# Pass one of a two-layer block: context's transforms as split products, with double buffers and another order on ScalarE

### What is the reference?

```python
def _autocorrelation(Q, K, V):          # 8 heads, L = 64
    qf = jnp.fft.fft(q, axis=2)
    kf = jnp.fft.fft(k, axis=2)
    corr = jnp.fft.ifft(qf * jnp.conj(kf), axis=2).real
    topk = int(C * np.log(L))           # 8
    w, idx = jax.lax.top_k(corr.transpose(0, 1, 3, 2), topk)
    w = jax.nn.softmax(w, axis=-1)
    pos = jnp.arange(L)[:, None]
    out = jnp.zeros_like(v)
    for i in range(topk):
        g = jnp.minimum(idx[:, :, None, :, i] + pos, L - 1)
        out = out + w[:, :, None, :, i] * jnp.take_along_axis(v, g, axis=2)
...
x = x + _L0_xattn_ref(_layernorm(x, axis=-1), ctx_4096, ctx_4096)
x = x + _L0_ffn_ref(_layernorm(x, axis=-1), lora_A, lora_B, W, bias, lora_weights)
x = x + _L1_xattn_ref(_layernorm(x, axis=-1), ctx_4096, ctx_4096, Wq, bq, ...)
x = x + _L1_ffn_ref(_layernorm(x, axis=-1), gate_w, up_w, down_w, ...)
```

### Which lines change?

- `transform` of context (K and V) becomes `context`: three products of fp32r halves, for both batches, in place of one f32 product for each.
- The halves of the constants are made once. Those of context are made in each round: the high part on ScalarE, the rest on VectorE (`first_context`), into two pairs of tiles in turn (`c_h, c_l` and `x_h, x_l`).
- x has two input buffers. Its statistics and its normaliser run a round earlier (`i + 4` where they ran at `i + 3`); context is loaded a round earlier too, once its halves are made.
- On ScalarE xn1 comes ahead of the turned weights, `layer_out` is that of `i - 2` and comes after xn1, and `second_norm` comes after the exponential.
- The adapter sums on VectorE are spread over rounds -2 and -1.
- The up weight is staged in eight pieces of 128x512 where it had four of 128x1024.

```diff
@@ tiles
+        x_ins = [x_in, one("x_in_odd", [P, D])]
+        dft_h, dft_l = one("dft_h", [P, 2 * P], F32R), one("dft_l", [P, 2 * P], F32R)
+        halves = ((c_h, c_l), (x_h, x_l))
@@ pieces
-        for n in range(DC):
-            PIECES.append(([(stage[(n + 1) % 2][:], up_v[:, n, :])], up_h, up_l, n))
-        FIRST_UP = 5
+        for n in range(2 * DC):
+            PIECES.append(([(stage[(n + 1) % 2][:, 0:D], up_v[:, n // 2, D * (n % 2):D * (n % 2 + 1)])], up_h, up_l, n))
+        FIRST_UP, MERGE_TURN = 5, 9
@@ SyncE
+            sp.dma_start(x_ins[1][:], rows(x_rows, 1)).then_inc(S["x_odd_loaded"], 16)
...
-                t = i + 3
-                if live(t) and t > 0:
-                    sp.wait_ge(S["v_ps"], t)
-                    sp.dma_start(ctx_t[:], rows(ctx_rows, t)).then_inc(S["ctx_loaded"], 16)
...
+                t = i + 5
+                if live(t):
+                    sp.wait_ge(S["xn1_s"], t - 1)
+                    sp.dma_start(x_ins[t % 2][:], rows(x_rows, t)).then_inc(x_loaded[t % 2], 16)
                 t = i + 4
                 if live(t):
-                    sp.wait_ge(S["xn1_s"], t)
-                    sp.dma_start(x_in[:], rows(x_rows, t)).then_inc(S["x_loaded"], 16)
+                    sp.wait_ge(S["c1_lo"], t)
+                    sp.dma_start(ctx_t[:], rows(ctx_rows, t)).then_inc(S["ctx_loaded"], 16)
@@ ScalarE
+            def first_context(t):
+                if live(t):
+                    act.wait_ge(S["ctx_loaded"], 16 * (t + 1))
+                    wait(act, S["v_ps"], t - 1)
+                    act.activation(halves[t % 2][0][:], ctx_t[:], ACT.Copy).then_inc(S["c1_hi"], 1)
+
+            act.wait_ge(S["dft_loaded"], 16)
+            act.activation(dft_h[:], dft[:, K0:W0], ACT.Copy).then_inc(S["dft_hi"], 1)
+            first_context(0)
...
+                t = i + 3
+                if t > 0:
+                    first_context(t)
+                if live(t):
+                    act.wait_ge(S["nb1_s"], t + 1)
+                    wait(act, S["q_ps"], t)
+                    act.activation(xn1[:], x_ins[t % 2][:], ACT.Identity, bias=nb1[:], scale=rs1[:]).then_inc(S["xn1_s"], 1)
+                layer_out(i - 2)
...
-                if i < LAST:
-                    second_norm(i)
                 t = i + 2
                 if live(t):
...
                     act.activation(weight[:], weight[:], ACT.Exp).then_inc(S["exp_s"], 1)
-                t = i + 3
-                if live(t):
-                    act.wait_ge(S["nb1_s"], t + 1)
-                    wait(act, S["q_ps"], t)
-                    act.activation(xn1[:], x_in[:], ACT.Identity, bias=nb1[:], scale=rs1[:]).then_inc(S["xn1_s"], 1)
+                if i < LAST:
+                    second_norm(i)
...
-                if i < LAST:
-                    layer_out(i - 1)
@@ GpSimd
+            normaliser(0, mv1, va1, rs1, nm1, nb1, 1)
...
-                t = i + 3
+                t = i + 4
                 if live(t):
                     wait(pool, S["xn1_s"], t)
                     normaliser(t, mv1, va1, rs1, nm1, nb1, 1)
@@ VectorE
+            def first_context(t):
+                if live(t):
+                    dve.wait_ge(S["c1_hi"], t + 1)
+                    wait(dve, S["v_ps"], t - 1)
+                    high, low = halves[t % 2]
+                    dve.tensor_tensor(low[:], ctx_t[:], high[:].bitcast(F32), ALU.subtract).then_inc(S["c1_lo"], 1)
+
+            first_stats(0)
+            dve.wait_ge(S["dft_hi"], 1)
+            dve.tensor_tensor(dft_l[:], dft[:, K0:W0], dft_h[:].bitcast(F32), ALU.subtract).then_inc(S["dft_lo"], 1)
+            first_context(0)
...
+                if i == -1:
+                    lora_sum(1)
+                    lora_sum(2)
...
+                if i == -1:
+                    lora_sum(3)
...
+                first_stats(i + 4)
...
+                if i + 3 > 0:
+                    first_context(i + 3)
@@ TensorE
+            def context(out_ps, col, t):
+
+                high, low = halves[t % 2]
+                products = ((dft_h, high), (dft_h, low), (dft_l, high))
+                for n, (w, m) in enumerate(products):
+                    for b in range(2):
+                        k = slice(SEQ * b, SEQ * (b + 1))
+                        last = pe.matmul(out_ps[:, D * b:D * (b + 1)], w[k, col - K0:col - K0 + P], m[k, :],
+                                         start=(n == 0), stop=(n == len(products) - 1))
+                return last
...
-                    pe.wait_ge(S["ctx_loaded"], 16 * (t + 1))
+                    pe.wait_ge(S["c1_lo"], t + 1)
                     wait(pe, S["vsw_s"], t)
-                    transform(ps_b, K0, ctx_t).then_inc(S["k_ps"], 1)
+                    context(ps_b, K0, t).then_inc(S["k_ps"], 1)
...
-                    transform(ps_b, V0, ctx_t).then_inc(S["v_ps"], 1)
+                    context(ps_b, V0, t).then_inc(S["v_ps"], 1)
```

More of the change, by code:

```diff
@@ L249, in build @@
             stage_hi stage_lo
-            nm1_s nb1_s nm2_s nb2_s x_loaded ctx_loaded res_loaded bn1_s mv1_s va1_s rs1_s xn1_s
+            dft_hi dft_lo c1_hi c1_lo nm1_s nb1_s nm2_s nb2_s x_loaded x_odd_loaded ctx_loaded res_loaded bn1_s mv1_s va1_s rs1_s xn1_s
             q_ps qf_s k_ps prod_s v_ps vf_s vsw_s corr_ps tops_s shift_s exp_s rep_s sum_s inv_s sub_s wgt_s
@@ L255, in build @@
         x2_stored = (S["x2_stored"], S["x2_odd_stored"])
+        x_loaded = (S["x_loaded"], S["x_odd_loaded"])
         block = ctx.enter_context(nc.Block())
@@ L360, in build, with staged @@
             PIECES.append(([(two[1 - n], wo_v[:, 2 * n:2 * n + 2, :])], wo_h, wo_l, n))
-        for n in range(DC):
-            PIECES.append(([(stage[(n + 1) % 2][:], up_v[:, n, :])], up_h, up_l, n))
-        FIRST_UP = 5
+        for n in range(2 * DC):
+            PIECES.append(([(stage[(n + 1) % 2][:, 0:D], up_v[:, n // 2, D * (n % 2):D * (n % 2 + 1)])], up_h, up_l, n))
+        FIRST_UP, MERGE_TURN = 5, 9
+        def staged(n, tile):
+            width = PIECE if n < FIRST_UP else D
+            return cols(tile, PIECES[n][3], width), width
         stage_in = (S["stage_in"], S["stage_odd_in"])
@@ L410, in body @@
                     sp.dma_start(x_res[:], rows(x_rows, t)).then_inc(S["res_loaded"], 16)
-                t = i + 3
-                if live(t) and t > 0:
-                    sp.wait_ge(S["v_ps"], t)
-                    sp.dma_start(ctx_t[:], rows(ctx_rows, t)).then_inc(S["ctx_loaded"], 16)
                 if early(i, 1):
                     load2(1)
+                t = i + 5
+                if live(t):
+                    sp.wait_ge(S["xn1_s"], t - 1)
+                    sp.dma_start(x_ins[t % 2][:], rows(x_rows, t)).then_inc(x_loaded[t % 2], 16)
                 t = i + 4
                 if live(t):
-                    sp.wait_ge(S["xn1_s"], t)
-                    sp.dma_start(x_in[:], rows(x_rows, t)).then_inc(S["x_loaded"], 16)
-                if i == len(PIECES):
+                    sp.wait_ge(S["c1_lo"], t)
+                    sp.dma_start(ctx_t[:], rows(ctx_rows, t)).then_inc(S["ctx_loaded"], 16)
+                if i == MERGE_TURN:
                     sp.dma_start(ex_t[:], expert_t.rearrange("(c p) n -> p c n", p=P)).then_inc(S["merge_in"], 16)
@@ L570, in body @@
                 if n is not None:
-                    hi, part = PIECES[n][1], PIECES[n][3]
+                    high, width = staged(n, PIECES[n][1])
                     act.wait_ge(stage_in[n % 2], LANDED[n])
@@ L575, in body @@
                         act.wait_ge(S["gate_split"], 2)
-                    act.activation(cols(hi, part, PIECE), stage[n % 2][:], ACT.Copy).then_inc(S["stage_hi"], 1)
+                    act.activation(high, stage[n % 2][:, 0:width], ACT.Copy).then_inc(S["stage_hi"], 1)
+                t = i + 3
[6 more added lines that the diff above has]
+                layer_out(i - 2)
                 if early(i):
@@ L818, in body @@
                 if n is not None:
-                    hi, lo, part = PIECES[n][1:]
+                    high, width = staged(n, PIECES[n][1])
+                    low, width = staged(n, PIECES[n][2])
                     pool.wait_ge(S["stage_hi"], n + 1)
-                    pool.tensor_tensor(cols(lo, part, PIECE), stage[n % 2][:], cols(hi, part, PIECE).bitcast(F32), ALU.subtract
+                    pool.tensor_tensor(low, stage[n % 2][:, 0:width], high.bitcast(F32), ALU.subtract
                                        ).then_inc(S["stage_lo"], 1)
@@ L965, in queries, with first_stats, lora_sum @@
                                       ).then_inc(S["q_s"], 1)
+            def first_stats(t):
+                if live(t):
+                    dve.wait_ge(x_loaded[t % 2], 16 * (t // 2 + 1))
+                    wait(dve, S["mv1_s"], t)
+                    dve.bn_stats(bn1[:], x_ins[t % 2][:]).then_inc(S["bn1_s"], 1)
+                    wait(dve, S["nb1_s"], t)
+                    dve.wait_ge(S["bn1_s"], t + 1)
```

(12 more changed lines are left out.)

### What does the profiler show before the change?

One profiled execution on the slowest core, in us unless ns is written; L12 is line 12 of the kernel. 1 busy time (PEld: TensorE's weight loads), 2 busy tenths in 40 slices (PEclk: granted clock), 3 DMA queues, 4 the chain that ended last, 5 costly groups with the idle time before them and its releaser, 6 DMA issues.

```text
span 688.6 us, 12434 instructions
## 1 busy us (share of the span) xinstructions
PE 658.7 (96%) x3898; PEld 477.8 (69%) x3898; DVE 495.7 (72%) x1123; ACT 421.8 (61%) x773; POOL 373.4 (54%) x461
## 2 busy tenths in 40 slices
PE   8789999999989997999999999999999999999986
PEld 3345555555556576788787787887878878787775
DVE  4778888888876777777677776776777767775444
ACT  4668787868647785674755746658367574664221
POOL 1648898987766524445455354553454544534351
PEclk9999999999999999999999999999999999999999
DMA  7333435453134431122212212123021220211000
GB/s 258 101 99 109 151 125 148 129 164 105 61 108 113 135 115 37 48 54 58 74 31 61 64 58 61 38 53 91 30 61 50 66 67 30 61 31 47 16 16 31
DMA packets 32118, 54.36 MB, mean 79 GB/s; under 512 B 5296, under 2 KB 7088, under 8 KB 32080
## 3 DMA queue, kind: packets, MB, share of 16 engines
q1 hardware_dynamic: 32080, 53.90, 26.6%
HBM read 36.84 MB, written 8.39 MB: 66 GB/s over the span
## 4 chain that ended last, share of the span: by engine, by line
PE 83%; DVE 10%; issue 3%; ACT 2%; POOL 1%; POOLq 0%; DVEq 0%; ACTq 0%
PE ps_b L1246 7%; PE wide L1246 7%; PE ps_b L1248 7%; PE ps_b L1247 7%; PE wide L1248 6%; PE wide L1247 6%; PE bank L1358 4%; PE ps_b L1291 4%; PE wide L1348 4%; PE ps_a L1291 4%; PE ps_b L1430 4%; PE ps_a L1246 2%; PE ps_a L1248 2%; PE ps_a L1247 2%; PE wide L1484 2%
## 5 line engine op out<-in xcount | busy, mean ns | idle before, releaser
L758 POOL TENSOR_TENSOR va<-mv,small 128x1 f32<-128x1 f32 x80 | 15.4, 193 | 156.5 <-DVE mv L1225 79.4
L723 ACT ACTIVATE stage<-wide 128x512 f32<-128x512 f32 x30 | 16.3, 595 | 83.7 <-PE bank L1531 83.7
L844 POOL TENSOR_TENSOR y_l<-y,y_h 128x512 fp32r<-128x512 f32 x16 | 21.9, 1370 | 72.5 <-ACT y_h L631 72.5
L1093 DVE RECIPROCAL y<-ps_b 128x256 f32<-128x256 f32 x32 | 55.9, 1748 | 0.4 <-PE ps_b L1430 0.4
L654 ACT ACTIVATE probs<-wide 128x1024 f32<-128x1024 f32 x32 | 32.8, 1025 | 36.1 <-PE wide L1484 36.1
L1246 PE MATMUL wide<-up_h,t_h 128*128 128x512 f32 x128 | 52.1, 407 | 1.5 <-DVE t_l L1177 1.5
L1248 PE MATMUL wide<-up_h,t_l 128*128 128x512 f32 x128 | 50.9, 397 | 0.0
L1247 PE MATMUL wide<-up_l,t_h 128*128 128x512 f32 x128 | 50.4, 394 | 0.0
L1246 PE MATMUL ps_b<-down_h,ht_h 128*128 128x512 f32 x120 | 49.6, 413 | 0.4 <-DVE ht_l L1165 0.4
L760 POOL TENSOR_TENSOR rs<-va,small 128x1 f32<-128x1 f32 x80 | 44.5, 557 | 6.3
L1248 PE MATMUL ps_b<-down_h,ht_l 128*128 128x512 f32 x120 | 47.1, 393 | 0.0
(11 more groups left out here) (227 smaller groups left out, 2100.5 us busy)
## 6 DMA issues: line engine op xcount, KB each, us to landing
q_stack<-qt_h SPq DMA_DIRECT2D x128, 64.0 KB, 2.0
x_in<-in_x SPq DMA_DIRECT2D x16, 256.0 KB, 2.7
ctx_t<-in_ctx SPq DMA_DIRECT2D x16, 256.0 KB, 2.6
x_res<-in_x SPq DMA_DIRECT2D x16, 256.0 KB, 2.7
x_in<-x_rows SPq DMA_DIRECT2D x16, 256.0 KB, 2.6
ctx_t<-in_ctx_turned SPq DMA_DIRECT2D x16, 256.0 KB, 3.0
x_res<-x_rows SPq DMA_DIRECT2D x16, 256.0 KB, 2.9
out<-stage SPq DMA_DIRECT2D x15, 256.0 KB, 3.0
```

The source lines that it names most:

```text
L1093: dve.reciprocal(y[:, :, b, :], part[:, 1]).then_inc(S["den_s"], 1)
```

### How long did it take before?

| | before |
|---|---|
| time, median of 3 runs | 694.11 us |
| profiled execution, its own time | 690.39 us |
| its span | 688.6 us |
| TensorE (PE) busy | 658.7 us, 96% |
| VectorE (DVE) busy | 495.7 us, 72% |
| ScalarE (ACT) busy | 421.8 us, 61% |
| GpSimd (POOL) busy | 373.4 us, 54% |
| granted TensorE clock, mean | 0.994 |

### What did the forecast say?

TensorE was taken to bound the kernel from about 60 us to the end of pass one, with pass two unchanged. 694.1 - 8.3 (split products) + 1.5 (returned waits) + 1 (first halves) - 2 (early stalls) = 686.3 us, range 681.5 to 692.0.

### Did it help?

About level: a run takes 0.42% less time than it did.

| | before | after |
|---|---|---|
| time, median of 18 runs each | 694.52 us | 691.98 us |
| lowest and highest | 690.56 to 698.69 us | 687.96 to 693.53 us |
| ratio, 95% interval | | 0.9958 (0.994 to 0.9976) |
| profiled execution, its own time | 690.39 us | 692.62 us |
| its span | 688.6 us | 690.8 us |

The change gives about 2.9 us by the ratio (0.42% of 694.5) and 2.5 us by the two medians, where 7.8 us were forecast; 691.98 us lies inside the range of 681.5 to 692.0 by 0.02 us. The two profiled executions say the opposite, 2.2 us longer after: they had different mean clocks, so their spans can't be subtracted. The execution of the changed kernel with the clock at 0.996 took 687.96 us, those at 0.986 took 691.48 to 693.53 us.

What follows compares the result with a forecast made beforehand.

Steps and rivals of the forecast that it cites:

- 1 us for the first halves: At the start, the first product waits for splits of the constants and of context, adding about 1 us.
- The step that failed: Context's two transforms per round: three split pairs, 0.70 us for mean 0.96; 0.26 less each, 8.3 us over 16 rounds.
- Sixteen rounds were counted: Pass one: the split products' saving of 0.52 us per round was taken for 16 rounds, 8.3 us.
- 2 us from the order and the buffers at the start: Second x buffer and spread adapter sums work against early stalls on VectorE's product, giving back some 2 us.
- the early stall that the forecast named: An early stall on VectorE's product, 2.80 us before, which the second x buffer and spread adapter sums should work against.
- 1.5 us given back by fuller engines: Added ScalarE copy and VectorE subtraction bring some waits back, GpSimd may hold a few rounds: 1.5 us off for both.
- the forecast worry: VectorE at about 10.3 us of a 10.95 us round brings waits back; GpSimd may hold rounds with 1,024-wide pieces.
- The strongest way to the other side: Split pair halves run one after the other: 1.40 us per transform, 14 us more, kernel 707 us; slower given 0.15.

### Why was the prediction right in direction and about three times too large?

Forecast: 8.3 us saved by split products, 1.5 us given back to stalls, 1 us for the first halves, 2 us won at the start by the second x buffer and the spread adapter sums; 686.3 us. Measured: 691.98 us, 2.5 us below before by the medians and 2.9 by the ratio. That this lies inside the range of 681.5 to 692.0 us, by 0.02 us, is luck: the main term of the sum was twice too large.

- **The step that failed: a split transform priced at three times 0.23 us, 0.70 in all, and from it "0.26 less per transform, 0.52 per round, 8.3 us over 16 rounds".** The price of what is replaced was right: from start to start a full-precision transform takes 0.96 us (0.95 to 0.97 wherever it stands in the round). The pairs repeat every 0.23 us, as forecast. But a split transform as a whole takes 0.80 to 0.81 us in its place, not 0.70: V's first pair, behind products of 128 rows, takes 0.34 us to the next where the others take 0.23, and K's last pair takes 0.32 us to the sum of another shape. That is 0.16 us less for each transform, not 0.26. Then the full-precision transform right after V takes 1.01 us where it took 0.96. Together Q and K take 1.76 us for 1.92, V and the weights' transform 1.82 for 1.92: 0.26 us less in a round, measured as rounds of 11.23 us for 11.49. This is the main cause of the outcome: half of the saving was never there. Why the pairs at the edge take 0.1 us more, and a full-precision transform at the same place next to nothing (0.96 us against four times 0.23), stays open. The 0.86 and 1.06 us from which the forecast took its mean are lengths in the chain of waits, which rest on modelled ends; their mean agrees with the starts, and the split transforms take 0.90 and 0.70 us there, mean 0.80.
- **Sixteen rounds were counted.** In the first two or three rounds of pass one TensorE waits for VectorE and ScalarE, and its gain there only lengthens its waits. To see this without the clock, both kernels were also run with unused full-precision products in TensorE's early waits, which keep its clock at the upper level; these are the fillers below. With them the second sum (TensorE's sum of the weighted values, one for each tile) comes at 43.62 us with the change and 44.08 without, and the fourteenth at 178.64 and 181.89 us: 2.8 us won in 12 rounds, 0.23 each, a few tenths having gone into one stall.
- **1 us for the first halves, which the first split product must wait for: right.** With fillers, the second sum came at 42.30 us where the order was changed but the products were not split, and at 43.62 us with the split: 1.3 us.
- **2 us from the order and the buffers at the start: right in size.** With fillers and whole products the second sum comes 1.8 us earlier than in the kernel before (42.30 against 44.08). But this doesn't show in a time: that kernel took 690.81 us where the kernel before with fillers took 689.43, as it lost 2.0 us once, in a VectorE instruction that ended only when GpSimd's did. In the plain executions the early stall that the forecast named went from 2.80 to 2.56 us only.
- **1.5 us given back by fuller engines: too much, with half pieces and the new order.** VectorE is at 74.5 of 80 us, and the only stall seen in steady rounds is one of 0.22 us, in a round that is 0.31 us longer than its neighbours. With split products alone, in the old order with whole pieces, the forecast worry was real: most rounds of about 11.55 us and no gain (ratio 1.0011, 0.9978 to 1.0043). That the split needs some of the other parts was not foreseen. Those parts without the split gave nothing either (0.9999, 0.9975 to 1.0023), but there one round of 13.54 us, 2.0 us too long by the same meeting of VectorE and GpSimd, hides what they win at the start. Together they give 0.9958. Which of the parts the split needs is not shown.
- **The strongest way to the other side** was that the halves of a pair run one after the other, 1.40 us for a transform and 707 us for the kernel (its own terms add up to about 708.7). It did not happen: pairs start 0.23 us apart.

The sum with the clock held by fillers: 0.5 us earlier at the second sum, 2.9 us over the next 13 rounds (from 44.08 to 191.45 us before, from 43.62 to 188.11 us after), some 0.5 us lost again in pass two, whose code is the same: 2.8 us between the spans of 687.5 and 684.7 us and 3.0 us between the medians. Why pass two runs 0.5 us longer stays open.

The clock widened the spread of every plain run, but does not explain the difference. Runs of the kernel before whose mean clock was 0.987 took 695.2 to 696.5 us, those at 0.996 or 0.997 took 690.0 to 690.7; the changed kernel took 691.5 to 693.5 us at 0.986 and 687.96 us at 0.996. Comparing only the two profiled executions (0.994 before, 0.986 after) would have made the change look 2.2 us slower. The Trainium skill, TensorE: Matmul & The Clock Gate, What's actually happening, says that the throttled state is the default and that activity releases it; the trace agrees, with the clock at 1.2 GHz in parts of the windows in which TensorE waited, and at 2.4 GHz throughout the same windows once they were filled.

### What carries over to other kernels?

Price the old step and the new one by the same measure, best from the start of its first instruction to the start of whatever comes behind it in its place: a repeat rate times a count (three times 0.23 us) leaves out what the edges cost, here 0.1 us of 0.8. When an engine is the limit by a small margin only, a faster step on it may pay only if the other engines' order is loosened with it, so test the parts singly and together. A part that seems to give nothing may hide a gain behind one unlucky meeting, so look at every round and not only at the time. And where the granted clock differs between executions, fill the early stalls of both kernels before comparing them: that alone brought the spread of the kernel before from 8 us (18 runs) to 2 us (6 runs), and its time down by 6 us.

### What did the runs show of the hardware that was not expected?

- Split products of 64 rows in the two halves of the array run side by side: a pair of 512 columns takes 0.23 us, as one of 128 rows does. A full-precision pair takes 0.96 us from start to start, 4.1 times as much. The Trainium skill, FP8 and Floating Point Precision, TensorE Precision Notes, says that true FP32 takes four passes; the trace agrees, with 0.96 us against four times 0.23.
- At a change of shape one step costs 0.1 us more: the first split pair of 64 rows after products of 128 rows takes 0.34 us to the next, and the first 128-row product after the weights' transform takes 0.33 to 0.34 us in both kernels, where 0.23 is usual. A full-precision transform takes 0.95 to 0.97 us in all four places of the round before.
- VectorE's work with both operands in SBUF waits for GpSimd's: in thirteen of its sixteen rounds in pass one the subtraction for context's low part began while GpSimd was at work, and each time it ended 0.54 to 0.56 us after GpSimd's instruction did (GpSimd 102.24, subtraction 102.78; 90.64 and 91.19; 135.40 and 135.95). Into one of its two tiles (`c_l`) it takes 1.01 us in the median and up to 1.68 us in pass one; the same form with little beside it in pass two takes 0.68. Both lines are of the changed kernel (shortest, median and longest in ns):

```profile
L957 DVE TENSOR_TENSOR c_l<-ctx_t,c_h x16: 673/676/841, 196.4 to 598.5; 128x512 fp32r<-128x512 f32 x16
L1011 DVE TENSOR_TENSOR c_l<-ctx_t,c_h x8: 693/1010/1682, 6.5 to 168.8; 128x512 fp32r<-128x512 f32 x8
```

The Trainium skill, SBUF — State Buffer, SBUF: two separate sides, says that a VectorE operation with two SBUF inputs and a GpSimd operation that reads SBUF lock each other out for a whole instruction. The trace agrees: a VectorE instruction that otherwise takes 0.22 us took 2.20 in one round of the changed kernel without the split, and ended 0.08 us after GpSimd's piece of 2.39 us did; the subtractions end with GpSimd's as above.
- Four groups of unused products in TensorE's waits of the first 45 us were worth 6.1 us to the kernel before and 5.5 us to the changed one (691.98 to 686.47 us).
